# Five hand-overs moved in an eight-stage transformer kernel: a turning behind scores, a quarter of a rope, table loads, warming products, a bias

### What is the reference?

```python
x = L0_attn_x                                      # (2, 1024, 128) f32
x = ln(x + L0_attn(x)); x = ln(x + L0_ffn(x))      # segmented and dilated attention, 16 heads of 8; butterflies, gelu
x = ln(x + L1_attn(x)); x = ln(x + L1_ffn(x))      # 16 heads of 64 with rope and a log bias; local attention, 2 layers
x = ln(x + L2_attn(x)); x = ln(x + L2_ffn(x))      # causal, 16 heads of 8; routed swiglu experts
x = ln(x + L3_attn(x)); x = ln(x + L3_ffn(x))      # 16 heads of 8; 1 shared and 8 routed experts, top 2 gates

def L2_attn(x):                                    # 16 heads of 8, causal
    sim = q @ k.T / sqrt(8), masked above the diagonal
    e = exp(sim - max(sim)); return (e / (sum(e) + exp(denom_bias)) @ v) @ Wo.T + bo
def L3_ffn(x):
    acc = gelu(x @ Ws1.T + bs1) @ Ws2 + bs2
    for e in range(8): acc += gates[:, e] * (gelu(x @ W1[e].T + b1[e]) @ W2[e] + b2[e])
    return SCALE * acc
```

### Which lines change?

In the first attention the turning of step 0 becomes a function, and it is queued after the fourth step's scores instead of before them. The last quarter's sum and high part of the first pair move from the end of the feed-forward block to the head of the next block. Three loads of the table set at the head of blocks go (the second local layer keeps its own). The causal attention has 9 warming products instead of 16. For the last expert, the bias times its gate is added to the tokens ahead of the expert before it, and its product is added by one fused pass per tile.

```diff
@@ first attention, TensorE
+            def turn(u):
+                if u == 0:
+                    pe.wait_ge(act_took, turned_free)
+                if u < U - 1:
+                    pe.wait_ge(d_ready, 2 * u + 2)
...
+                for i in range(4):
+                    n = 4 * u + i
+                    if n >= 2:
+                        pe.wait_ge(t_taken, n - 1)
+                    for t in range(GROUP):
+                        mm = pe.transpose(t_bank[n % 2][:, t * P:(t + 1) * P], probs[:, u % RING, i, t, :],
+                                          k.ident[:, :])
+                    mm.then_inc(t_full, 1)
...
                     mm.then_inc(s_full, 1)
                 if m == 0:
                     pe.wait_ge(w.v_loaded, 32)
+                if m == LAG + 1:
+                    turn(0)
                 for kind, tg in early[m]:
...
-                u = m - LAG
-                if 0 <= u < U:
...
+                if 1 <= m - LAG < U:
+                    turn(m - LAG)
@@ feed-forward block, GpSimd and ScalarE
-            for n in range(4):
+            for n in range(3):
                 pair.pool_sum(pool, n)
...
-            pair.scalar_high(act, 3)
             act.wait_ge(norm.xT_ready, NG)
             act.wait_ge(pair.v_taken, 2)
-            act.wait_ge(pair.high_ready, 8)
+            act.wait_ge(pair.high_ready, 6)
@@ next block, GpSimd, VectorE, ScalarE
+                    pool.sem_inc(qk_roped.sem, 3)
+                    nc.gpsimd.tensor_tensor(rot[:, 1, :], rot[:, 1, :], across[:, 1, :], ALU.add
+                                            ).then_inc(qk_roped.sem, 1)
...
                             if hp == 0 and n == 0:
+                                dve.wait_ge(high_ready.sem, high_ready.at(0, 3))
                                 pair.vector_low(3, 0)
                                 pair.vector_low(3, 1).then_inc(low_ready.sem, 1)
...
+                    act.wait_ge(qk_roped.sem, qk_roped.at(0, 3))
+                    for j in range(2):
+                        ins = nc.scalar.copy(pair.places(3, j)[0], rot[j * L1_D:(j + 1) * L1_D, 1, :])
+                    ins.then_inc(high_ready.sem, 1)
@@ local attention layers, causal attention, last stage: ScalarE
-            a_.preload_act_table_set(ROOT_TABLES)
+            if last:
+                a_.preload_act_table_set(ROOT_TABLES)
...
-                nc.scalar.preload_act_table_set(ROOT_TABLES)
...
-            a_.preload_act_table_set(ROOT_TABLES)
@@ causal attention, TensorE
-                keep_warm(pe, acc_bank[:, 0:3 * C], k.ident[:, :], w[:, :], 16)
+                keep_warm(pe, acc_bank[:, 0:3 * C], k.ident[:, :], w[:, :], 9)
@@ last stage, VectorE
             def expert(e):
 
+                if e == E - 2:
+                    own.step(v_.tensor_tensor(by_tile(scaled[:, 0, :]), w.b2r[:, E - 2:E - 1, :].broadcast_to([P, OWN, C]),
+                                              router.gates[:, :, E - 2:E - 1].broadcast_to([P, OWN, C]), ALU.mult))
+                    own.step(v_.tensor_tensor(x[:, :], x[:, :], scaled[:, 0, :], ALU.add))
+                if e == E - 1:
+                    dve.wait_ge(e_done, E)
+                    for i in range(OWN):
+                        c = slice(i * C, (i + 1) * C)
+                        own.done(v_.scalar_tensor_tensor(x[:, c], out_bank[e % 2][:, c], router.gates[:, i, e - 1:e],
+                                                         x[:, c], ALU.mult, ALU.add))
+                    own.wait()
+                    return
```

More of the change, by code:

```diff
@@ L680, in job @@
                 mm.then_inc(job_full, 1)
+            def turn(u):
[3 more added lines that the diff above has]
+                    pe.wait_ge(d_ready, 2 * u + 2)
+                else:
+                    pe.wait_ge(d_ready, 2 * u + 1)
+                    pe.wait_ge(last_ready, 1)
+                for i in range(4):
[6 more added lines that the diff above has]
+                    mm.then_inc(t_full, 1)
             pe.wait_ge(made, 3)
@@ L1479, in _ @@
                     p_full.start(pool)
-                    for s in (cols_ready, qk_roped):
-                        start_second(pool, s)
+                    start_second(pool, cols_ready)
+                    qk_roped.start(pool)
+                    pool.sem_inc(qk_roped.sem, 3)
+                    nc.gpsimd.tensor_tensor(rot[:, 1, :], rot[:, 1, :], across[:, 1, :], ALU.add
+                                            ).then_inc(qk_roped.sem, 1)
                     def body(hp, odd, plan):
@@ L1671, in _ @@
                         s.start(act)
-                    for s in (logs, bias_ready, v_ready, high_ready):
+                    for s in (logs, bias_ready, v_ready):
                         start_second(act, s)
+                    high_ready.start(act)
+                    act.sem_inc(high_ready.sem, 3)
+                    act.wait_ge(qk_roped.sem, qk_roped.at(0, 3))
+                    for j in range(2):
+                        ins = nc.scalar.copy(pair.places(3, j)[0], rot[j * L1_D:(j + 1) * L1_D, 1, :])
+                    ins.then_inc(high_ready.sem, 1)
                     def body(hp, odd, plan):
```

### Where does the old version spend its time?

The page is one execution under the profiler, slowest core; times in us unless marked ns, Lnnn a source line. Parts: engine busy times, 40 slices in busy tenths (PEclk is TensorE's granted clock), DMA queues, the critical chain, the costliest instruction groups (busy, mean ns, idle before and its releaser), DMA issues. The chain is left out here.

```text
span 1171.0 us, 25054 instructions; the slowest of 8 cores (1156.0 to 1171.0 us)
## 1 busy us (share of the span) xinstructions
PE 1066.2 (91%) x9740; PEld 748.1 (64%) x9740; DVE 799.8 (68%) x1683; ACT 696.0 (59%) x1345; POOL 569.8 (49%) x677
## 2 busy tenths in 40 slices
PE   5897979999999999999989888989899988997987
PEld 3677648887888888888847755665333335562457
DVE  6793567779786877866668657755778863567833
ACT  5664557868686877776457636643366663123744
POOL 6672256767676767666446316511355550242310
PEclk8799989999999999999989999999899999997999
DMA  4000135532433424240041104101511500002100
GB/s 122 2 3 1 28 79 116 162 94 64 96 80 79 96 62 114 59 101 2 1 141 43 24 1 91 30 15 31 162 42 32 199 1 8 1 8 86 39 1 5
DMA packets 46687, 67.99 MB, mean 58 GB/s; under 512 B 15530, under 2 KB 22266, under 8 KB 45930
## 3 DMA queue, kind: packets, MB, share of 16 engines
q1 hardware_dynamic: 45520, 65.72, 21.8%
q10 hardware_dynamic: 1050, 0.68, 0.3%
HBM read 25.09 MB, written 2.37 MB: 23 GB/s over the span
## 5 line engine op out<-in xcount | busy, mean ns | idle before, releaser
L1494 POOL TENSOR_TENSOR l_probs<-l_probs,l_row_inv 128x1024 f32<-128x1024 f32 x128 | 242.0, 1911 | 135.4 <-DVE l_row_inv L1615 135.4
L1627 DVE CUSTOM_DVE_ANT_0 l_probs<-bank,l_neg_bias 128x1024 f32<-128x1024 f32 x128 | 151.7, 1222 | 50.0 <-PE bank L1528 49.8
L1693 ACT ACTIVATE l_probs<-l_probs,l_neg_max 128x1024 f32<-128x1024 f32 x128 | 146.3, 1146 | 10.4 <-DVE l_neg_max L1627 8.7
L1528 PE MATMUL bank<-l_k_rows,l_q_rows 128*128 128x512 f32 x512 | 137.7, 411 | 10.6 <-DVEq L1379 6.9
L1703 ACT COPY l_probsT<-bank 128x512 f32<-128x512 f32 x128 | 74.7, 585 | 100.6 <-PE bank L1545 100.5
L1561 PEld LDWEIGHTS bank<-l_probsT,l_v 128*64 128x64 f32 x2048 | 110.5, 137 | 24.0 <-ACT l_probsT L1703 18.5
L1561 PE MATMUL bank<-l_probsT,l_v 128*64 128x128 f32 x2048 | 125.7, 276 | 0.0
L1545 PE MATMUL bank<-ident,l_probs 128*128 128x128 f32 x1024 | 124.5, 274 | 0.8 <-ACT l_probsT L1703 0.7
L1545 PEld LDWEIGHTS bank<-ident,l_probs 128*128 128x128 f32 x1024 | 114.3, 140 | 12.8 <-ACT l_probsT L1703 1.5
L2954 ACT ACTIVATE l_probs_T<-bank 128x512 f32<-128x512 f32 (+1 forms) x192 | 86.6, 490 | 58.9 <-PE bank L2813 57.7
L1528 PEld LDWEIGHTS bank<-l_k_rows,l_q_rows 128*128 128x128 f32 x512 | 92.4, 190 | 42.7 <-DVEq L1379 12.3
(11 more groups left out here) (463 smaller groups left out, 2227.5 us busy)
## 6 DMA issues: line engine op xcount, KB each, us to landing
residual<-x_new SPq DMA_DIRECT2D x112, 64.0 KB
l_k_rows<-l_roped_high SPq DMA_DIRECT2D x56, 128.0 KB, 2.4
l_k_rows<-l_roped_low SPq DMA_DIRECT2D x56, 128.0 KB, 2.4
f_w<-in_L_w SPq DMA_DIRECT2D x2, 2304.0 KB, 12.6
f1l_v_skewed<-f1l_v SPq DMA_DIRECT2D x32, 130.0 KB, 2.4
l_q_rows<-l_roped_high SPq DMA_DIRECT2D x30, 128.0 KB, 2.4
l_q_rows<-l_roped_low SPq DMA_DIRECT2D x30, 128.0 KB, 2.4
f1w_tab<-in_F_xpos SPq DMA_DIRECT2D x2, 1024.0 KB, 6.2
```

The source lines that it names most:

```text
L1494: nc.gpsimd.tensor_tensor(p, p, rinv[:, u:u + 1].broadcast_to([P, L]), ALU.mult).then_inc(p_full.sem, 1)
L1528: mm = pe.matmul(slots[j][:, i * 512:(i + 1) * 512], q_rows[:, odd, j, n * P:(n + 1) * P], k_rows[:, part, odd, j, i * 512:(i + 1) * 512], ...
L1627: nc.vector.tensor_tensor_reduce(probs[:, ring_of(now, n), j, :], slots[j][:, :], nbias[:, odd, j, c0:c0 + L], 1.0, HUGE, ALU.add, ALU.min ...
L1693: nc.scalar.activation(p, p, ACT.Exp, bias=nmax[:, u:u + 1], scale=-1.0, accum_out=rsum[:, u:u + 1]).then_inc(e_full.sem, 1)
```

### What were the times without the change?

| what | before |
|---|---|
| time, median of three runs | 1180.57 us (1178.18 to 1181.0) |
| the profiled execution's own time | 1172.82 us |
| its span, slowest core (6) | 1171.0 us |
| spans of the 8 cores | 1156.0 to 1171.0 us |
| mean granted TensorE clock of the cores | 0.961 to 0.974 |
| TensorE matmul busy | 1066.2 us (91%) |
| VectorE busy | 799.8 us (68%) |
| ScalarE busy | 696.0 us (59%) |
| GpSimd busy | 569.8 us (49%) |

### Did it help?

Change in run time: -0.54%.

| what | before | after |
|---|---|---|
| time, median | 1180.57 us (1177.89 to 1294.69, five runs) | 1173.5 us (1171.14 to 1200.34, five runs) |
| ratio of the times, 95% interval | | 0.9946 [0.9924, 0.9969] |
| the profiled execution's own time | 1172.82 us | 1174.65 us |
| its span, slowest core (6) | 1171.0 us | 1172.9 us |
| spans of the 8 cores | 1156.0 to 1171.0 us | 1162.5 to 1172.9 us |

The medians say 7 us won; the two profiled executions stand the other way round, 1.8 us apart. Executions of one kernel differ in length here by how long some of the cores were granted a reduced clock of 0.81, and the comparison of medians can't be read without that; what follows therefore goes by single cores and single stages.

What follows compares the result with a forecast made beforehand. The span was taken as a chain of eight stages, each waiting for its slowest hand-over. Gains of 2.0 + 1.2 + 0.4 + 0.8 = 4.4 us gave 1176.2 us, range 1170.5 to 1180.5.

Steps and rivals of the forecast that it cites:

- last expert's bias: At the kernel's end, three chained passes of 1.37 us become two short ones of about 0.3 us each: 0.8 us won.
- turning behind the fourth scores: First attention: fourth scores run ahead of the first turning, winning about 3.7 us on VectorE; 2.0 us counted.
- last quarter of the first pair: Feed-forward block's end: it ends at about 149.8 instead of 151.0 us, moved work hiding under the first scores; 1.2 us won.
- nine warming products: Ahead of the causal scores: a transfer releases the first scores, so seven products fewer win nothing.
- table load of the causal stage: Head of the causal stage: the 1.28 us load delays the first copy by about 0.4 us, which is won.
- the carry to the stage's end: First attention: of about 3.7 us won on VectorE by moving the turning, 2.0 us last to the stage's end.
- the adverse case: Causal attention: TensorE, idle over 4 us, drops its clock; sixteen scores take 0.5 us more each, 8 us lost; slower: 0.10.

### Why was the prediction right in its number and wrong in its sum?

**The main cause of the measured 7 us is not the change.** The comparison gave 1180.57 us before and 1173.5 us after (0.9946 [0.9924, 0.9969]), but the two programs are equally long. On another chip the ratio of the same two programs was 1.0005 [0.9959, 1.0051]. In executions where every core had a mean granted clock of 0.954 or more the kernel before takes 1170.8 to 1176.0 us and the changed one 1171.1 to 1174.7 us. Single cores with such a clock differ by +0.4 ± 0.5 us, the stages added up over cores that had no reduced clock in them give 1164.9 ± 0.8 us before and 1165.1 ± 0.8 us after, and the five parts, each read from its own stage, add up to -0.3 ± 0.6 us. The cause, as far as it is known, is TensorE's granted clock. The time of this program is that of its slowest core, and 0.81 granted for about 150 us makes a core some 15 to 20 us longer (one profile of the kernel before has 1177.3 to 1185.0 us on six such cores, 1160.2 and 1165.2 us on the other two). On the other chip one pair at a mean clock of 0.947 made 1180.58 us of a program that took 1170.82 us without. The four lower of the five runs of before in the first comparison (1177.89 to 1181.0 us) lie at that height, and four of the five of the changed kernel (1171.14 to 1174.65 us) lower, although the one of 1174.65 us had 46 to 50 us at 0.81 on four cores itself. The spans of the cores in those runs of before were not kept, so that they had such a pair is inferred from the height; that the change itself doesn't win 7 us is measured.

The prediction forecast 1176.2 us and a gain of 4.4 us. The measured time lay in its range and on its side, but by luck: the difference came, as far as is known, from the clocks of the executions compared, and the sum of the five terms, which measured comes to about nothing, held to the end of its stage in only one of its five terms, the last expert's bias.

| part | forecast | measured in its stage |
|---|---|---|
| turning behind the fourth scores | -2.0 us | +0.3 ± 0.5 |
| last quarter of the first pair | -1.2 | -1.3 in the block, -0.6 after the next |
| nine warming products | 0 | +0.95 behind the first scores |
| table load of the causal stage | -0.4 | with the products -0.3 ahead of the first scores, +0.7 for both parts together |
| last expert's bias | -0.8 | -0.72 |
| sum | -4.4 | about -0.3 ± 0.6 |

**The turning: the carry to the stage's end failed.** The forecast took 3.7 us won on VectorE by putting the fourth scores ahead of the first turning (TensorE's transposing of the probabilities), and carried 2.0 us of it to the end. The first steps of it were there: the fourth scores came 3.9 us earlier, VectorE's 6.18 us of idle time in front of their maximum went, their subtraction still waited for the end of the turning and came 2.7 us earlier. But the fifth scores came only 0.5 us earlier and the eighth 0.2 us later, and the stage was as long (82.65 ± 0.34 us with the turning in front, 83.00 ± 0.37 us behind). Two things took the gain. First, the turning still starts when ScalarE and VectorE release it and still stands in TensorE's queue, ahead of the following value products and the fifth scores; only the fourth scores' own 1.2 to 1.5 us moved out of the queue behind it. A linear fit of the stage's length over the 64 cores of eight profiles (by order and by time at TensorE's lower level) gives 1.01 ± 0.13 us won at the same time at that level, so the term was sized at twice its worth. Second, TensorE spent 16.4 us per core at its lower level in that stretch instead of 12.3 us. In the profile of the changed kernel, half a turning took 1.97 us behind an idle time of 1.87 us, where the half before it took 1.09 us. By the same fit each microsecond at the lower level goes with 0.33 us more, so the 4.1 us more account for 1.4 us and the rest is gone. No run held the clock while the order changed, so this second part is argued from the fit and not shown by a run. The extra comes behind the fifth scores (5.9 us, then 10.5 us); which idle time starts it was not taken apart.

**The quarter: priced right, and half given back.** Moving the last quarter's sum and casts into the next block ends the feed-forward block 1.3 us earlier (36.2 to 34.9 us up to the first scores of the pair attention), for a forecast of 1.2 us (the forecast's own terms, 145.64 + 2.38 + 2 us, give 150.0 and not 149.8 us, so 1.0 us). What failed is that the moved work would hide for nothing: from the first to the fifth block of scores the changed order took about 0.7 us longer (25.7 to 26.4 us), and the later blocks don't win it back. Over this whole stretch TensorE was at its lower level as long with either order (7.5 and 7.3 us per core), but later: between the second and the fourth block 5.8 us instead of 3.7 us, and that part took 13.3 us instead of 12.5 us. Three cores of the changed kernel that had only 3.4 us there took 25.2 us for the whole, no longer than the fastest cores before. So the place of the lower clock fits as the cause, but no run isolated it.

**The products: the zero failed.** Fewer products were to cost nothing, because a transfer releases the first causal scores. On core 6, where this was read, it does; on 15 of the 22 cores without a reduced clock the scores followed the sixteen products without idle time, so that the products came last, and with nine the scores came 0.3 us earlier on average, the removed table load included. But sixteen products end as the scores begin, and nine end 2.4 to 5.3 us before them. TensorE then fell to its lower level up to 3.0 us before the first scores on 22 of 32 cores, and at most 1.7 us after them on the rest; with sixteen it fell 3.8 to 8.6 us after them. With only the nine products of the changed kernel put back to sixteen, the stretch from the first causal scores to the first shifted scores (those with the minima taken off) went from 13.9 to 13.1 us. This was the adverse case that the prediction named, with its mechanism right and its price of 8 us far too high: the sixteen steps are paced by VectorE's reductions (six of them back to back in 4.97 us with full clock), so the slower matmuls seem mostly to hide behind those. A rule of the Trainium skill ("TensorE: Matmul & The Clock Gate", What's actually happening) is that the lower clock is TensorE's default and activity lifts it; the trace agrees, 0.22 us for a masking product right behind the warming products and 0.31 us after an idle time of 4.70 us.

**The table load: off the path.** A load of 1.28 us went from the head of the causal stage, and the first copy came only 0.13 us earlier (1.26 to 1.13 us after the projections begin), since the first projection's end releases it. The load had stood almost all in idle time; 0.4 us was too much. For the two other loads that went (ahead of the first local layer and of the last attention) the stages show no clear difference (+0.5 ± 0.4 and -0.3 ± 0.3 us). The Trainium skill ("ScalarE: Activation LUTs", What ACT_TABLE_LOAD costs) gives 1283 ns for a load; the trace agrees, with 1.28 us, and the time was still not worth its length.

**The bias: right.** Adding the last expert's bias ahead of time was to win 0.8 us. From the last expert's product to the statistics it takes 0.76 us instead of 1.48 us on every core: two fused passes in place of three chained ones, at the very end, where nothing runs beside them.

### What carries over to other kernels?

A gain on an engine that was idle counts only as far as the next wait that it shortens: follow it for two or three steps of the loop, and for each engine's queue, before carrying any of it to the end of the stage. An idle stretch of TensorE has a second price, the lower clock behind it. So taking away work that only filled a wait (seven products) can cost time (0.95 us here), and an order that lets the engine rest in other places can eat the gain (over the whole kernel TensorE was at its lower level 73 us per core before and 90 us after, on cores without a reduced clock). Where the slowest of eight cores is the metric, compare stage by stage over many cores and look at every core's granted clock first, stretch by stretch and not only as a mean; half a per cent between medians is less than what one reduced pair of cores adds.

### What did the runs show of the hardware?

- A third level of TensorE's clock, 0.81, comes to pairs of cores: in the 88 executions of the experiments, 166 pairs (0 and 1, 2 and 3, and so on) had a core with a mean clock under 0.95, and in 164 of them both cores had. In 45 cases both pairs of a die were reduced in the same execution, so 74 of the 164 pairs stood beside a pair that was not. The Trainium skill ("TensorE: Matmul & The Clock Gate", Seeing it yourself) tells of a limit on peak current that takes the whole die to 13/16 of the clock. The level agrees with the 0.81 of these traces; the reach differs, with 0.81 on cores 0 and 1 beside 0.98 and 0.99 on cores 2 and 3 in the same 100 us, and here the measurement decides. It can also come to a whole die for a short time: in the profile of the changed kernel cores 4 to 7 all had it in three stretches of 15.2 us.
- It needs no change of the program: executions of the unchanged kernel went from 1170.82 to 1294.69 us, and one profile of it has no stretch at 0.81 on any of its eight cores, another has about 150 us on six of them.
- In the first attention, where several engines pace the loop in turn, each further microsecond at TensorE's lower level went with a third of a microsecond of the stage's length (0.33, by a fit over 64 cores).
